# A shorter routing chain, down weights in pieces of 32 partitions, and the last tile's layer norm moved

### What is the reference?

```python
x = x + xattn(layernorm(x), ctx)          # x (8, 256, 1024); 32 heads of 32, 8 key heads, RoPE, Wo
h = layernorm(x).reshape(2048, 1024)
vals, idx = top_k(softmax(h @ gate_w.T), 2)            # 16 experts, 2 chosen
w[rows, idx] = vals / vals.sum(-1)
hid = silu((h @ g.T)) * (h @ u.T)                      # (2048, 16, 112)
out = x + einsum('bei,hei,be->bh', hid, d, w)          # all float32
```

### What does the change do?

Attention's last tile gets its layer norm, and its store, in the router, spread between the router's own VectorE work; the wait for the output's stores moves to the router's end. The experts are chosen in three groups of tiles (8, 4, 4), the first two inside the router. The counts come from one product of rounded operands, and the running sums from two scans. The lists are made in 8 parts instead of 16, with one float32 share in place of a high and a low half, and with float32 operands in the products. TensorE gets filler products (12, 40 and 16) that nothing reads. The row index is made first, and the first two fetches of rows are issued in the routing stage. The zeros of the output's spare rows are stored in the first stage. The down weights have another layout in HBM and are loaded as four blocks of four pieces, 32 partitions each (the last 16), three of the blocks in the router as its input tiles come free.

```diff
-CHOSEN_EARLY = 10
+GROUPS = (0, 8, 12, NTILE)
...
+                sp.wait_ge(zeroed, 1)
+                for i in range(2):
+                    sp.dma_start(keep["rest"][i * P:(i + 1) * P, :].rearrange("p (a n) -> p a n", a=4),
+                                 zeros[:].unsqueeze(1).broadcast_to([P, 4, D // 4])).then_inc(keep["zero_out"], 16)
                 for half in range(2):
                     store_keys(NBLK - 2 + half, half)
+                sp.wait_ge(keep["zero_out"], 32)
...
+def load_down(sp, io, keep, i):
+
+    for first in range(0, INTER, 32):
+        last = min(first + 32, INTER)
+        sp.dma_start(keep["down"][first:last, bass.ts(i, NE // 4 * D)],
+                     io["down"][i * INTER + first:i * INTER + last, :]).then_inc(keep["down_in"], 16)
+
+
+def fetch_rows(pool, keep, i):
+
+    pool.indirect_dma_start(
+        out=keep["rows_x"][i % ROWS][:], out_offset=None, in_=keep["xn"][:, :],
+        in_offset=bass.IndirectOffsetOnAxis(ap=keep["row"][:, i:i + 1], axis=0)).then_inc(keep["rows_in"][i % ROWS], 16)
...
                 store_x1(B - 1, 1)
-                store_xn(B - 1, 1)
-                for t in range(QT):
-                    sp.wait_ge(x1_out[t], 16 * B)
...
                         residual(B - 1, 2 * t + h)
-                    for i in range(LN_PARTS):
-                        layer_norm(B - 1, t, i)
+                    if t < QT - 1:
+                        for i in range(LN_PARTS):
+                            layer_norm(B - 1, t, i)
+                dve.wait_ge(x1_done, B * OUTS)
...
                 sp.dma_start(gate[:], io["gate"].rearrange("(k p) e -> p k e", p=P)).then_inc(gate_in, 16)
                 for i in range(3, EARLY // PAIR):
                     load_early(sp, keep, i)
-                for out in keep["xn_out"]:
-                    sp.wait_ge(out, 16 * B)
-                load_gu(sp, io, keep, 1)
+                sp.wait_ge(keep["xn_out"][0], 16 * B)
+                sp.wait_ge(keep["xn_out"][1], 16 * (B - 1))
+                load_gu(sp, io, keep, 2)
                 for i in range(EARLY // PAIR, NPAIR - 1):
                     n, former = i * PAIR, i - EARLY // PAIR
                     sp.wait_ge(t_ready, (former + 1) * PAIR)
                     sp.dma_start(x[:, former * PAIR:(former + 1) * PAIR, :], keep["xn"][n * P:(n + PAIR) * P, :]
                                  .rearrange("(t p) n -> p t n", p=P)).then_inc(x_in[former], 16)
-                for k in range(2, KC - 2):
+                load_gu(sp, io, keep, 3)
+                sp.wait_ge(normal, 1)
+                sp.dma_start(keep["xn"][(NTILE - 1) * P:, :], keep["last_x"][:, 1, :]).then_inc(keep["xn_out"][1], 16)
+                load_gu(sp, io, keep, 1)
+                for k in range(4, KC - 2):
                     load_gu(sp, io, keep, k)
+                for i, turned in ((1, 8), (2, EARLY), (0, NTILE - PAIR)):
+                    sp.wait_ge(t_ready, turned)
+                    load_down(sp, io, keep, i)
                 sp.wait_ge(t_ready, NTILE)
                 load_gu(sp, io, keep, 0)
+                for out in keep["x1_out"]:
+                    sp.wait_ge(out, 16 * B)
...
+                pool.memset(one[:], 1.0).then_inc(const_made, 1)
+                pool.memset(keep["carry"][:], 1.0).then_inc(const_made, 1)
+                pool.wait_ge(const_made, 2)
+                pool.memset(keep["carry"][:].rearrange("p (e t) -> p e t", e=NE)[:, :, 0:1], 0.0)
+
+                pool.affine_select(out=below[:], in_=one[:], compare_op=ALU.is_gt, fill=0.0, base=0,
+                                   pattern=[[1, P]], channel_multiplier=-1).then_inc(const_made, 1)
+                pool.wait_ge(const_made, 3)
+                pool.tensor_tensor(keep["ranker"][:], below[:], one[:], ALU.subtract)
+                pool.tensor_tensor(keep["adder"][:], one[:], one[:], ALU.mult)
...
+                rows = keep["last_x1"][:, 1, :]
+                for h in range(2):
+                    dve.bn_stats(stats[:, h, :], rows[:, bass.ts(h, D // 2)]).then_inc(stat_step, 1)
+                dve.wait_ge(stat_step, 2)
+                dve.bn_aggr(mean_var[:], stats[:].rearrange("p a b -> p (a b)")).then_inc(stat_step, 1)
+                dve.wait_ge(stat_step, 3)
...
-                    if n + 1 == NTILE:
+                    if n == 3:
+                        rsqrt_guess(dve, stat_step, 3, rstd[:], mean_var[:, 1:2], half[:], bits[:])
+                    if 4 <= n < 4 + NEWTON:
+                        rsqrt_newton(dve, stat_step, 7 + 4 * (n - 4), rstd[:], half[:], work[:])
+                    if n == 4 + NEWTON:
+                        dve.tensor_scalar(keep["last_x"][:, 1, :], rows, mean_var[:, 0:1], rstd[:, 0:1],
+                                          ALU.subtract, ALU.mult).then_inc(normal, 1)
+                    if n == NTILE - 5:
                         dve.wait_ge(prefer_made, 1)
-                        dve.wait_ge(b_done, CHOSEN_EARLY // PAIR)
-                        choose(dve, keep, 0, CHOSEN_EARLY)
-
-
-def choose(dve, keep, first, last):
-
-    n = [0 if first == 0 else CHOOSE_STEPS]
+                        dve.wait_ge(b_done, GROUPS[1] // PAIR)
+                        choose(dve, keep, 0, 0)
+                    if n == NTILE - 3:
+                        choose(dve, keep, 0, 1)
+                dve.wait_ge(b_done, GROUPS[2] // PAIR)
+                choose(dve, keep, 1, 0)
+                choose(dve, keep, 1, 1)
...
+def choose(dve, keep, group, c):
+
+
+    first, last = GROUPS[group], GROUPS[group + 1]
+    n = [group * CHOOSE_STEPS + c * 6]
...
-        PART = NTILE // 8
-        HELD = 4
+        PART = NTILE // 4
+        HELD = 3
         PARTS = TOPK * NTILE // PART
 
 
-        VALUES = 3
-        lane_hot = [sb(f"lane_hot{i}", [P, PART, SLOTS], F32R) for i in range(HELD)]
+        VALUES = 2
+        lane_hot = [sb(f"lane_hot{i}", [P, PART, SLOTS]) for i in range(HELD)]
         tile_hot = [sb(f"tile_hot{i}", [P, PART, COLS]) for i in range(HELD)]
-        listed = [sb(f"listed{i}", [P, PART, VALUES, COLS], F32R) for i in range(HELD)]
-        share_hi = sb("share_hi", [P, TOPK, NTILE], F32R)
-        share_lo = sb("share_lo", [P, TOPK, NTILE])
+        listed = [sb(f"listed{i}", [P, PART, VALUES, COLS]) for i in range(HELD)]
...
-                    for v, part in ((1, share_hi[:].bitcast(F32)), (2, share_lo[:])):
-                        pool.tensor_tensor(listed[i % HELD][:, :, v, :], tile_hot[i % HELD][:], over_lanes(part[:, c, tiles], COLS),
-                                           ALU.mult).then_inc(share_done, 1)
+                    pool.tensor_tensor(listed[i % HELD][:, :, 1, :], tile_hot[i % HELD][:], over_lanes(share[:, c, tiles], COLS),
+                                       ALU.mult).then_inc(shared, 1)
+                pool.wait_ge(rows_made, 1)
+                for i in range(ROWS):
+                    fetch_rows(pool, keep, i)
 
             @block.sync
             def _(sp):
-                sp.wait_ge(consts, 9)
-                for i in range(2):
-                    sp.dma_start(keep["rest"][i * SLOTS:(i + 1) * SLOTS, :].rearrange("p (a n) -> p a n", a=4),
-                                 zeros[:].unsqueeze(1).broadcast_to([P, 4, D // 4])).then_inc(zero_out, 16)
-                for e in range(0, NE, 4):
-                    sp.dma_start(keep["down"][:, e * D:(e + 4) * D], io["down"][:, e * D:(e + 4) * D]).then_inc(keep["down_in"], 16)
-                sp.wait_ge(zero_out, 32)
+                load_down(sp, io, keep, 3)
 
             @block.tensor
             def _(pe):
 
-                pe.wait_ge(consts, 9)
+                def busy(pe, times):
+
+
+                    for i in range(times):
+                        pe.matmul(ps_idle[:], keep["ident"][:], keep["ident"][:], start=True, stop=True)
+
+                busy(pe, 12)
                 pe.wait_ge(mask_done, 1)
-                flat = mask[:].rearrange("p t e -> p (t e)")
-                pe.matmul(ps_r[:].rearrange("p t e -> p (t e)"), before[:], flat, start=True, stop=True)
-                pe.matmul(ps_c[:].rearrange("p t e -> p (t e)"), ones[:], flat, start=True, stop=True).then_inc(ranks_ready, 1)
+                pe.matmul(ps_c[:], keep["adder"][:], mask[:], start=True, stop=True).then_inc(ranks_ready, 1)
+                pe.matmul(ps_r[:], keep["ranker"][:], mask[:], start=True, stop=True).then_inc(ranks_ready, 1)
+                busy(pe, 40)
...
-                    pe.wait_ge(share_done, 2 * n + 2)
+                    pe.wait_ge(shared, n + 1)
+                    if n == PARTS - 1:
+                        pe.wait_ge(owner_done, 1)
+                        pe.matmul(ps_w[:], owner[:NST, 0:1], keep["ident"][:NST, :NST], start=True, stop=True).then_inc(owner_turned, 1)
...
+                busy(pe, 16)
...
-                choose(dve, keep, CHOSEN_EARLY, NTILE)
-                dve.wait_ge(consts, 9)
+                choose(dve, keep, 2, 0)
```

(154 more changed lines are left out.)

10 lines of the change are left out of this document (6 added, 4 removed).

### What did one profiled run look like?

One profiled execution on the slowest core, in us unless ns is written; L12 is line 12 of the kernel. 1 busy time (PEld: TensorE's weight loads), 2 busy tenths in 40 slices (PEclk: granted clock), 3 DMA queues, 4 the chain that ended last, 5 costly groups with the idle time before them and its releaser, 6 DMA issues. The chain is left out here.

```text
span 1162.7 us, 21651 instructions
## 1 busy us (share of the span) xinstructions
PE 1056.0 (91%) x7513; PEld 885.1 (76%) x7513; DVE 685.7 (59%) x1393; ACT 527.6 (45%) x1488; POOL 558.8 (48%) x771
## 2 busy tenths in 40 slices
PE   6998999999767999999999999996738999999995
PEld 5987778888556888888888888876627888888883
DVE  5686667663467688888888888855681222222221
ACT  5213122020188777777777777703332333333331
POOL 5431254353478666666666666610052444444442
PEclk9998999999988999999999999998858999999998
DMA  8733373437767757575564744169884888898885
GB/s 281 234 145 106 130 199 109 127 108 158 187 163 171 175 141 171 137 171 151 141 169 123 180 112 121 45 242 367 355 245 120 184 179 179 188 198 186 184 185 91
DMA packets 89726, 199.28 MB, mean 171 GB/s; under 512 B 8672, under 2 KB 50656, under 8 KB 87904
## 3 DMA queue, kind: packets, MB, share of 16 engines
q1 hardware_dynamic: 75328, 146.10, 44.1%
q0 software_dynamic: 13536, 49.29, 19.8%
q10 hardware_dynamic: 768, 2.62, 0.9%
HBM read 134.02 MB, written 63.96 MB: 170 GB/s over the span
## 5 line engine op out<-in xcount | busy, mean ns | idle before, releaser
L964 POOL TENSOR_SCALAR a_prob<-a_prob,a_inverse 128x256 f32<-128x256 f32 x512 | 245.7, 498 | 155.2 <-DVE a_inverse L976 155.2
L915 ACT ACTIVATE a_prob<-a_s,a_neg_max 128x256 f32<-128x256 f32 x512 | 236.6, 480 | 31.0 <-DVE a_neg_max L1044 30.8
L1044 DVE TENSOR_REDUCE a_neg_max<-a_s 128x4 f32<-128x1024 f32 x128 | 156.1, 1220 | 45.2 <-PE a_s L852 43.7
L1576 PE MATMUL e_g<-gu,e_x_t 128*128 x752 | 152.3, 356 | 2.2 <-ACT e_x_t L1621 2.2
L1576 PEld LDWEIGHTS e_g<-gu,e_x_t 128*128 128x128 f32 x752 | 140.5, 193 | 16.5 <-issue 16.1
L863 PE MATMUL a_t<-ident,a_prob 128*128 128x128 f32 x1024 | 136.3, 277 | 12.2 <-DVE a_prob_t L980 6.3
L863 PEld LDWEIGHTS a_t<-ident,a_prob 128*128 128x128 f32 x1024 | 116.3, 142 | 16.7 <-issue 9.6
L1546 POOL DMA_INDIRECT out<-e_y,kept_token x47 | 74.5, 1585 | 104.5 <-DMA out<-e_y,kept_token 78.6
L921 ACT COPY a_prob_t<-a_t 128x512 f32<-128x512 f32 x128 | 76.2, 595 | 74.2 <-PE a_t L863 74.2
L893 PE MATMUL a_o<-a_w_hi,a_c_hi 128*128 128x512 f32 x232 | 102.1, 440 | 8.2 <-POOL a_c_lo L951 7.4
L569 PE MATMUL q_q<-rounded,q_w_hi 128*128 128x512 f32 (+1 forms) x256 | 103.2, 403 | 5.4 <-DVE q_x_lo L604 3.9
(11 more groups left out here) (217 smaller groups left out, 1942.5 us busy)
## 6 DMA issues: line engine op xcount, KB each, us to landing
rounded<-q_scr SPq DMA_DIRECT2D x128, 256.0 KB, 6.1
gu<-gu SPq DMA_DIRECT2D x8, 1792.0 KB, 16.9
kv_raw<-ctx_t SPq DMA_DIRECT2D x16, 512.0 KB, 5.7
space<-x SPq DMA_DIRECT2D x16, 512.0 KB, 5.0
q_scr<-q_q_hi SPq DMA_DIRECT2D x32, 256.0 KB, 2.7
q_scr<-q_q_lo SPq DMA_DIRECT2D x32, 256.0 KB, 3.3
rounded<-k_scr SPq DMA_DIRECT2D x32, 256.0 KB, 8.5
a_x<-x SPq DMA_DIRECT2D x8, 1024.0 KB, 7.0
```

What stands on the lines that cost most here:

```text
L915: e = act.activation(prob[:, n % RING, r, :], ps_s[n % 2][:, r, :], ACT.Exp, bias=neg_max[:, n % RING, r:r + 1], accum_out=total[:, n % RI ...
L964: e = pool.tensor_scalar(prob[:, n % RING, r, :], prob[:, n % RING, r, :], inverse[:, n % RING, r:r + 1], 1.0, ALU.mult, ALU.mult)
L1044: dve.tensor_reduce(neg_max[:, n % RING, :], ps_s[n % 2][:], AX.X, ALU.max, negate=True).then_inc(max_done, 1)
L1576: mm = pe.matmul(ps_g[par][:].rearrange("p a b -> p (a b)"), x_t[par][:, k, :], gu[:, k, bass.ds(e * G, G)], start=k == 0, stop=k == KC - 1)
```

### What were the times without the change?

| | before |
|---|---|
| measured, median of 3 runs | 1163.96 us (1163.74 to 1164.76) |
| profiled execution | 1164.41 us, span 1162.7 us |
| TensorE busy | 1056.0 us (91%) |
| VectorE busy | 685.7 us (59%) |
| GpSimd busy | 558.8 us (48%) |
| ScalarE busy | 527.6 us (45%) |

### What was expected?

TensorE was taken to set the pace from the first expert tile, so each microsecond earlier there counts fully. Savings of 23.6 us, including 1 us for TensorE's clock at the router, less 4.5 left about 19: 1145 us, range 1139 to 1153.

### Did it help?

New time over old: 1.0061, so slower.

The kernel after takes 1172.76 us (median of 8 runs, 1167.01 to 1175.68), the kernel before 1164.36 us beside it (8 runs, 1162.14 to 1169.37). The ratio is 1.0061, with a 95% interval of 1.004 to 1.0083 (the two medians alone give 1.0072): slower by 0.6%, where 1.6% faster was forecast. The profiled execution took 1174.75 us, with a span of 1173.0 us.

A forecast was written before the change was run, and what follows sets the result against it.

The forecast's parts named there:

- fetches sharing the engines with weights: Row fetches competing with weight loads for the DMA engines; one of three losses for which 4.5 us together were taken back.
- a deduction of 4.5 us for three things: Taken back for fillers delaying first list products, choices delaying the router's VectorE, and fetches sharing engines with weights: 4.5 us.
- The strongest counter-case of the prediction: Down weights in 32-partition pieces at a third of 305 GB/s take 70 us, first expert waits: 1175 us; slower 0.04.
- The fetch inside the routing stage: From last list product to first turned row: row index made first, fetch inside the stage, 8.1 to 5 us: 3 us.
- The router's start: After attention's last store: layer norm and closing waits moved, router starts near 789.4 instead of 796.02 us: 6.6 us.
- The chain of short operations: Between router's last product and experts, TensorE waits for short VectorE operations; each microsecond saved there shortens the whole by one.
- The choice and the counts: After the router's last product: rounded products for the counts save 1.5 us, choosing by three groups 1 us.
- From the last count to the first one-hot: In routing, two scans replace twenty copies, additions and fills, and other operations leave: 5 of 10.0 us go.
- The list products: In routing, eight parts for sixteen, without the shares' low half, take 12 us instead of 14.7: 2.5 us.
- The clock at the experts' start: First turn and first expert products run at half clock; filler products may keep the upper one: an estimated 3 us.

### Why was the prediction wrong?

The forecast was 1145 us, by a sum of shorter steps up to the first expert products; measured were 1172.76 us, slower by 0.6%. **The main cause: the first fetch of token rows shares the DMA engines with the down weights, and pieces of 32 partitions slow these down.** With 5.5 MB of the 7.3 MB of down weights left out, the change took 1154.51 us, 18.3 us less than with them. The pieces (with their layout) put alone into the kernel before made it slower, 1174.65 against 1165.83 us. Whole blocks of 112 partitions put back into the change brought it from 1172.76 to 1164.02 us. The layout in HBM does nothing that these runs can show: alone in the kernel before it gave a ratio of 0.9984 (0.9967 to 1.0001), and the change with the old layout and the pieces took 1172.63 us. So of the 27.8 us between forecast and measurement 18.3 go with these weights, and 8.7 already with whole blocks; the other 9.5 us lie in terms of the sum that came smaller, below.

- **The weights were a second bound already, and the sum left them out.** This is the step that failed: every microsecond of a shorter chain was counted as a microsecond of the whole, and "fetches sharing the engines with weights" stood only in a deduction of 4.5 us for three things. In the trace before, the first row fetch goes out at 868.76 us and the last packet of down weights ends at 868.74 us. A fetch 10 us earlier meets these weights unless they come earlier too; they came later, until 881.2 us. The fetch alone lost 20.1 us (24.7 us from issue to the first turned row, before 4.6): the first fetch landed after 17.4 us instead of 4.5, and the rest is the stage's end, which waited for the second fetch as well.
- **The rate of the pieces.** The strongest counter-case of the prediction was that the pieces move at a third of the old rate, the first expert waits for the down weights, and the time is 1175 us; "slower" had a chance of 0.04. The slow pieces came. That the time came too is in part luck: the rate fell to two thirds and not to a third, and what waited was the fetch of the token rows, not the products with these weights. In the change the trace has 192 to 200 GB/s while the pieces are under way (832 to 860 us), against 284 to 292 GB/s for the down weights before (842 to 862 us); the 305 GB/s that the prediction went by hold a store of zeros too. The Trainium skill, page "SBUF — State Buffer", section "Door 1: The DMA port swizzle (why `[64,N]` ≈ `[32,N]`)", says that partitions 0 to 31 reach 8 of 16 ports, and gives about 218 GB/s as the limit for them against 436 for all 128. The trace agrees for these two: 192 to 200 GB/s in pieces, and 423 GB/s for the gate and up weights on 128 partitions. The blocks of 112 partitions, at 284 to 292 GB/s, lie between. No run cuts the blocks into as many transfers over all 112 partitions; that the partitions count, and not the number of transfers, is argued from the packets: with the engines full, one of 16 KB took 1.25 us in pieces and 0.92 us in blocks.
- **The fetch inside the routing stage: 3 us forecast.** It went out sooner, 0.7 us after the last list product instead of 3.5. But GpSimd drains at the stage's end until its fetches have landed, for 23.5 us, and all engines wait there. With three quarters of the weights left out the drain still took 7.4 us, and the list's end to the first turn took 9.3 us against 8.1 before: the move alone gains nothing. With the fetches put back into the expert stage, and all weights loaded, the change took 1170.79 us, a ratio of 1.0048 (1.0027 to 1.0068), not told apart from the change.
- **The router's start: 6.6 us forecast.** From attention's last product to the first turn it fell from 8.8 to 1.9 us, as forecast. But the router's first load, 64 KB of gate weights, landed in 6.8 us instead of 2.3. It was issued while the engines were still full of earlier transfers (a share of 0.90 from 792 to 794 us; before, 0.52 from 796 to 798.5). TensorE went idle for 4.8 us, and its granted clock was 0.50 (1.2 GHz) until 805.3 us (before until 799.0). From attention's last product to the router's last only 1.4 us were gained.
- **The chain of short operations: right in kind and nearly in size.** The choice and the counts: 2.0 us gained (7.2 to 5.2 us from the router's last product to the last count), 2.5 forecast. From the last count to the first one-hot: 10.0 to 5.6 us, 5 forecast to go and 4.4 went. The list products: 14.7 to 12.7 us, 2.5 forecast and 2.0 gained. These, the router's 1.4 us and the fetch's earlier issue (2.7 us) make 12.5 us; less the 20.1 us of the fetch that is 7.6 us slower, near the 8.4 us between the medians.
- **The clock at the experts' start: 3 us forecast, none came.** With the fillers the granted clock was 1.00 (2.4 GHz) from 839.5 to 866.8 us, after 3.4 us at 0.50. But TensorE waited for the rows for over 20 us, the clock was 0.50 again from 866.8 to 890.7 us, and the first turn took 1.97 us as before; the first expert products took 5.06 us instead of 5.45.

What stays open: whole blocks in the change, directly behind the gate and up weights, move at 213 to 242 GB/s (832 to 850 us), and at 276 to 292 GB/s at their old place. So with whole blocks the change ends level with the kernel before and not 11 us below it. Neither layout nor pieces explain that, and no run here shows the cause.

### What carries over to other kernels?

Before a chain is shortened, see when the transfers under it end: where their last packet falls together with the chain's end, as here, both must become shorter, and the sum of the chain alone is no forecast. Weigh the partitions of a transfer before cutting it: pieces of 32 partitions moved at two thirds of the rate of 112, with the engines just as full. A fetch moved ahead of a stage's end gains only what isn't then spent in that end waiting for it.

### What did the runs show that was not expected?

- The busy share of the DMA engines hides the loss: it is 0.98 at 192 GB/s, 1.02 at 284 and 1.01 at 423. A 16 KB packet took 1.25 us (median) in pieces and 0.92 us in blocks of 112 partitions in the kernel before.
- The two fetches, which GpSimd issues, were not served ahead of the queued weights: of 0.5 MB each, they took 17.4 and 21.6 us to land beside the weights, and 4.5 and 5.0 us in the kernel before, where the weights were through. The Trainium skill, page "DMA: Bandwidth & Descriptors", section "Queues, rings and completion order", says that each engine takes turns between the queues that it has work for, by packets. The trace agrees: from 864 to 880 us, 1.0 MB of fetched rows moved among 2.2 MB of weights.
- GpSimd's drain at the end of a stage waits for the indirect transfers that it issued: 23.5 us with two fetches under way, 1.0 us without. In the change it ends at 882.4 us, when the second fetch has landed (882.3 us).
- A scan over 128x256 takes 0.69 us where the shifted copies and additions that it replaced took 3.2 (840.79 to 844.01).
